# Graph attention with residual norm: attend matmuls over 64 rows of one graph, in turn in the two row halves, instead of 128 rows

**Profile.** One profiled execution on the slowest core, in us unless ns is written; L12 is line 12 of the kernel. 1 busy time (PEld: TensorE's weight loads), 2 busy tenths in 40 slices (PEclk: granted clock), 3 DMA queues, 4 the chain that ended last, 5 costly groups with the idle time before them and its releaser, 6 DMA issues.

```text
span 1685.7 us, 21596 instructions
## 1 busy us (share of the span) xinstructions
PE 1667.2 (99%) x7808; PEld 1397.8 (83%) x7808; DVE 836.6 (50%) x1456; ACT 656.7 (39%) x1105; POOL 35.4 (2%) x69
## 2 busy tenths in 40 slices
PE   8999999999999999999999999999999999999997
PEld 7888888888888888888888888888888888888885
DVE  5224717355371735537173553717355371735536
ACT  5222615234161523516152351615335161533515
POOL 0000000000000000000000000000000000000000
PEclk9999999999999999999999999999999999999998
DMA  5112212113021210302121030212103021220301
GB/s 215 38 63 100 91 51 88 65 35 118 12 90 50 85 68 30 123 12 90 50 84 68 25 128 12 90 50 81 72 25 128 12 90 50 78 75 25 115 1 63
DMA packets 46102, 115.66 MB, mean 69 GB/s; under 512 B 5120, under 2 KB 7168, under 8 KB 46080
## 3 DMA queue, kind: packets, MB, share of 16 engines
q1 hardware_dynamic: 46080, 115.36, 19.5%
HBM read 81.79 MB, written 33.55 MB: 68 GB/s over the span
## 4 chain that ended last, share of the span: by engine, by line
PE 98%; DVE 1%; issue 1%; ACT 0%; DMA 0%; POOLq 0%; POOL 0%; SPq 0%; DVEq 0%
PE psum L255 29%; PE psum L256 29%; PE psum L257 29%; PE psum L311 4%; PE psum L309 4%; PE psum L341 3%; ACT gathered L416 0%; DMA raw_wk<-wk_t 0%; DVE rows_a L555 0%; DVE stats L558 0%; DVE v_split L454 0%; DVE rows_b L572 0%; DVE rows_c L572 0%; DVE wk_lo L454 0%; DVE rows_b L555 0%
## 5 line engine op out<-in xcount | busy, mean ns | idle before, releaser
L255 PE MATMUL psum<-xt_hi,m_hi 128*128 128x512 f32 x1024 | 399.6, 390 | 0.0
L256 PE MATMUL psum<-xt_lo,m_hi 128*128 128x512 f32 x1024 | 399.5, 390 | 0.0
L255 PE MATMUL psum<-wv_hi,xt_hi 128*128 128x512 f32 x1024 | 398.8, 389 | 0.0
L256 PE MATMUL psum<-wv_lo,xt_hi 128*128 128x512 f32 x1024 | 398.7, 389 | 0.0
L257 PE MATMUL psum<-xt_hi,m_lo 128*128 128x512 f32 x1024 | 398.3, 389 | 0.0
L257 PE MATMUL psum<-wv_hi,xt_lo 128*128 128x512 f32 x1024 | 398.3, 389 | 0.0
L454 DVE TENSOR_TENSOR yt<-psum,yt 128x512 fp32r<-128x512 f32 x128 | 88.5, 691 | 495.8 <-ACT yt L373 491.3
L416 ACT ACTIVATE gathered<-psum 64x512 f32<-64x512 f32 x512 | 303.4, 593 | 10.4 <-PE psum L341 1.5
L373 ACT ACTIVATE yt<-psum 128x512 fp32r<-128x512 f32 x128 | 76.5, 597 | 569.6 <-PE psum L257 569.2
L454 DVE TENSOR_TENSOR v_split<-psum,v_split 64x512 fp32r<-64x512 f32 x256 | 176.3, 689 | 104.1 <-ACT v_split L373 99.0
L257 PEld LDWEIGHTS psum<-xt_hi,m_lo 128*128 128x128 f32 x1024 | 192.3, 188 | 40.7
(11 more groups left out here) (47 smaller groups left out, 1030.6 us busy)
## 6 DMA issues: line engine op xcount, KB each, us to landing
landing<-x_t SPq DMA_DIRECT2D x128, 256.0 KB, 2.7
rows_a<-x SPq DMA_DIRECT2D x32, 512.0 KB, 3.6
out<-rows_a SPq DMA_DIRECT2D x32, 512.0 KB, 2.7
rows_b<-x SPq DMA_DIRECT2D x16, 512.0 KB, 4.7
rows_c<-x SPq DMA_DIRECT2D x16, 512.0 KB, 4.0
out<-rows_b SPq DMA_DIRECT2D x16, 512.0 KB, 2.8
out<-rows_c SPq DMA_DIRECT2D x16, 512.0 KB, 3.0
raw_wq<-wq_t SPq DMA_DIRECT2D x16, 256.0 KB, 8.2
```

What stands on the lines that cost most here:

```text
L255: nc.tensor.matmul(dst, left[0], right[0], start=first, stop=False)
L256: nc.tensor.matmul(dst, left[0], right[1], start=False, stop=False)
```

**Timings so far.**

| | before |
|---|---|
| time, median of 3 runs (lowest to highest) | 1686.69 us (1686.56 to 1686.75) |
| span of the profiled execution | 1685.7 us |
| TensorE matmul busy | 1667.2 us, 99%, 7808 instructions |
| TensorE weight load busy | 1397.8 us, 83%, 7808 instructions |
| VectorE busy | 836.6 us, 50% |
| ScalarE busy | 656.7 us, 39% |
| GpSimd busy | 35.4 us, 2% |
| chain that ended last | PE 98%, DVE 1%, issue 1% |
| mean granted TensorE clock | 0.997 of full speed |

**Computes.**

```
v = x @ weight                                  # per graph: 64 x 1024
q, k = x @ wq, x @ wk
alpha = max(q @ k^T, 0) * (adj != 0)            # 64 x 64 per graph
alpha = softmax(alpha, axis=1)                  # over n, the rows
x = layernorm(x + alpha @ v)                    # over the 1024 features
```

**Modification.** v is split in place: the high part of a whole 128-row tile goes to one slice of v_split, the low part to the other, each graph staying in its own partitions. The attention's parts stay in their graph's partitions too, and attn loses a dimension. An attend of one half of the columns was two 128-row matmuls, one per graph; it is now four 64-row matmuls, high and low v of each graph summed in PSUM, with the graphs, and so the row halves, in turn. The copies and subtracts that fill v_split and attn become one instruction each over 128 partitions. The output shape of a matmul stays 128 x 512.

```diff
--- before.py
+++ after.py
@@ -85,7 +85,7 @@
         landing = place("landing", [P, 2, 4, P], f32)
         rows_c = place("rows_c", [P, D], f32)
 
-        attn = place("attn", [P, TILES, 2, 2, NODES], f32r)
+        attn = place("attn", [P, TILES, 2, NODES], f32r)
         gathered = place("gathered", [P, 2, D], f32)
         adj_int = place("adj_int", [P, TILES, NODES], i32)
         edge = place("edge", [P, TILES, NODES], f32)
@@ -337,9 +337,10 @@
                 for h in range(2):
                     o = slice(h * H, h * H + H)
                     pe.wait_ge(v_lo_ready, g * 8 + (2 * t + h + 1))
-                    for b in range(2):
-                        last = nc.tensor.matmul(attended[b][:, o], attn[:, t, b, :, :].rearrange("p s n -> p (s n)"),
-                                                v_split[:, t % 2, b, o], start=True, stop=True)
+                    for s in range(2):
+                        for b, rows_b in enumerate(GRAPHS):
+                            last = nc.tensor.matmul(attended[b][:, o], attn[rows_b, t, :, :].rearrange("p s n -> p (s n)"),
+                                                    v_split[rows_b, t % 2, s, o], start=(s == 0), stop=(s == 1))
                     last.then_inc(attended_done, 1)
 
             def group(g, before, more):
@@ -402,8 +403,7 @@
                 act.wait_ge(v_done, g * 8 + (2 * t + h + 1))
                 if h == 0:
                     wait(act, attended_done, g * 8 + (2 * t - 2))
-                for b, rows_b in enumerate(GRAPHS):
-                    high(v_split[rows_b, t % 2, b, h * H:(h + 1) * H], proj[h][rows_b, :]).then_inc(v_hi_ready, 1)
+                high(v_split[:, t % 2, 0, h * H:(h + 1) * H], proj[h]).then_inc(v_hi_ready, 1)
 
             def gather(g, t):
 
@@ -482,11 +482,8 @@
 
             def v_low(g, t, h):
                 o = slice(h * H, h * H + H)
-                for b in range(2):
-                    dve.wait_ge(v_hi_ready, g * 16 + (4 * t + 2 * h + b + 1))
-                    last = low(v_split[GRAPHS[1 - b], t % 2, b, o], proj[h][GRAPHS[b], :],
-                               v_split[GRAPHS[b], t % 2, b, o])
-                last.then_inc(v_lo_ready, 1)
+                dve.wait_ge(v_hi_ready, g * 8 + (2 * t + h + 1))
+                low(v_split[:, t % 2, 1, o], proj[h], v_split[:, t % 2, 0, o]).then_inc(v_lo_ready, 1)
 
             STEPS = 6
 
@@ -531,15 +528,9 @@
                     .then_inc(softmax_step, 1)
                 step(g, 6)
                 wait(dve, attended_done, g * 8)
-                for b in range(2):
-                    for half in (b, 1 - b):
-                        last = nc.vector.tensor_copy(attn[GRAPHS[half], :, b, 0, :], score[GRAPHS[b], :, :])
-                last.then_inc(attn_hi_ready, 1)
+                nc.vector.tensor_copy(attn[:, :, 0, :], score[:, :, :]).then_inc(attn_hi_ready, 1)
                 dve.wait_ge(attn_hi_ready, g + 1)
-                for b in range(2):
-                    for half in range(2):
-                        last = low(attn[GRAPHS[half], :, b, 1, :], score[GRAPHS[b], :, :], attn[GRAPHS[b], :, b, 0, :])
-                last.then_inc(attn_ready, 1)
+                low(attn[:, :, 1, :], score[:, :, :], attn[:, :, 0, :]).then_inc(attn_ready, 1)
 
             def residual(g, t):
 
```

**Outcome.** Run time went up by 1.5%.

| | before | after |
|---|---|---|
| time, median (lowest to highest) | 1686.62 us (1686.27 to 1686.75) | 1712.78 us (1712.55 to 1712.88) |
| ratio to before | | 1.0154, 95% interval 1.0142 to 1.0167 |
| span of the profiled execution | 1685.7 us | 1710.8 us |
| TensorE matmul busy, instructions | 1667.2 us, 7808 | 1694.5 us, 8064 |
| VectorE busy | 836.6 us | 705.7 us |

The change makes the kernel 26.2 us slower. VectorE lost 131 us of work and ScalarE 87 us, and TensorE gained 27 us of busy time, about as much as the kernel became longer.

The account below looks back on a forecast made before the run. The prediction took TensorE to bound the kernel. From 1686.7 us it added 13 us for shape changes (0.2 us per attend, 64 times) and took off 1.3 us at the end: 1698 us, range 1685 to 1744.

Parts of the forecast that it names:

- The direction and the bound: Whole kernel: TensorE bounds it at 98% of the span; slower by over 0.2% was given chance 0.65.
- the term that was mis-sized: In and out of each attend: changing between whole-array and half-array work costs 0.2 us per attend, 64 times, 13 us.
- bounds for that term: Twice per attend, 0.16 us of depth and up to 0.19 us of weight load come bare: 20 to 45 us at most.
- The overlap: In each attend, two matmuls in different row halves run together, so it stays four slots of 0.23 us; weight loads allow it.
- The case that the halves run one after the other: In the attends: 256 more slots of 0.227 us add 58 us, 1743 us in all; chance one in five.
- The gain at the end: TensorE's 3.49 us wait before the last attend: one copy and one subtract go, 0.6 + 0.7 = 1.3 us earlier.

**Why the prediction was wrong.**

**The direction and the bound were right.** The forecast said that TensorE bounds the kernel without a pause around the change, so that the work taken off ScalarE and VectorE would buy nearly nothing and anything added to TensorE would show in full. VectorE lost 131 us of busy time and ScalarE 87 us, and the kernel went from 1686.62 to 1712.78 us.

**The main cause, and the term that was mis-sized.** The forecast named the change between whole-array and half-array work as what is left once the matmuls of the two row halves overlap. It took 0.2 us for it per attend (the attention matmuls of one tile), 13 us in all, and so came to 1698 us. It is 0.44 us per attend: from the product ahead of an attend to the third behind it, 2.03 us pass after the change and 1.59 passed before. 64 times 0.44 is 28 us. Each attend now makes TensorE go from 128-row to 64-row matmuls and back. Each of the two changes costs about 0.2 us: the first matmul of the new shape starts 0.32 to 0.33 us behind the last of the old one, where an ordinary distance of starts, a slot, is 0.227, and the second follows only after another 0.34 us. The weight load of the first matmul starts together with it and not a slot ahead. With only the attend matmuls of the changed kernel taken back to 128 rows, everything else kept, it took 1684.36 us. With 64-row matmuls alone put into the kernel before, half as many as in the change and none in pairs, it took 1714.20 us against 1686.82, 0.43 us per attend. With 47 attends of the changed kernel cut in two, which adds 47 visits to the half-array shape and no matmul, it took 1732.60 us, 0.42 us for each visit more; the same cut in the kernel before made no difference (1687.22 us). And with 96 rows in place of 64 the kernel before took 1688.96 us, so it is the half-array shape that costs and not the missing rows. The Trainium skill has a rule on this in TensorEngine Tiling (Array Packing), Key Properties: changing the tiling mode, not just the tile, drains TensorE. The traces agree that each change costs time, 0.2 us each way here; that the time is a drain they do not show by themselves.

The forecast had bounds for that term, 0.16 us of pipeline depth and 0.19 us of weight load for each change, 20 to 45 us in all, and then took 13 us, less than the lower one. No row stood behind that discount. The size lay inside the bounds: 0.2 us for a change is between 0.16 and 0.35, and 28 us between 20 and 45. That the loss is made up of those two parts is not shown. Had the sum kept to them, with both ways in and out paid, it would have been at least 1686.7 + 20 - 1.3 = 1705.4 us.

**The overlap was right.** The forecast took it that matmuls in different row halves run together, so that eight cost four slots, and that the weight loads allow it, since the score matmuls, each with a load, follow each other every 0.12 us. After the change, past the long first step of an attend, the pairs follow each other every 233 to 235 ns, against a slot of 227, and both of a pair start within 4 ns. The case that the halves run one after the other, put at 1743 us, did not come. It was the wrong thing to give the weight of the upper range to: the loss was at the edges of the attend, not in it.

**The gain at the end was undersized.** The forecast took one copy and one subtract off the last attend's wait, 1.3 us. The wait fell from 3.49 to 1.27 us with whole-array matmuls on the new layout, 2.2 us. Before, the second half's subtracts waited not for its copies, which had ended 1.25 us earlier, but behind VectorE's residual work for the tile before. So its saved copy gave nothing, while the first half's copy and subtract and its own subtract did: 0.6 + 2 x 0.7 = 2.0 us. Net: 64 x 0.44 - 2.2 = 26 us, and 26.2 was measured.

**Left open.** Whether TensorE waits for the array to run empty and then loads, or the load is merely not taken ahead, these traces don't tell: both start at the same moment. Nor do they tell the load's part from the matmul's, as the two change shape together. It makes no difference to the count of changes.

**What to carry to other kernels.**

On a kernel that TensorE bounds, count how often the stream of matmuls changes between whole-array and half-array shapes, not only how many slots the small matmuls need: each change cost 0.2 us here, nearly a whole 512-column matmul, and the eight paired matmuls, in four slots as the four whole ones before, saved TensorE nothing to pay for it. If both shapes are needed, put the small matmuls together in few visits. Where the work allows a contraction over 96 rows, that cost 0.03 us an attend here in place of 0.43; other numbers of rows were not run. The layout half of the change, one instruction over 128 partitions for two to four over 64 each, in v's copies and subtracts and in the attention's parts, took 218 us off the busy time of ScalarE and VectorE together, but off the path that is worth only the 2.5 us that showed with the whole array.

**What the runs showed of the hardware that was not expected.**

- Matmuls in different row halves need not stand next to each other in the program. With both matmuls of one graph first and then both of the other, the kernel took 1712.35 us against 1712.78 in turn, and the eight matmuls of an attend still took four slots. In program order they would have needed five, so the other half's first matmul, 7 ns behind the first of all, started past one that waited for its own half. The Trainium skill, TensorE: Matmul & The Clock Gate, The mechanism, has matmuls start strictly in program order. This run differs from that across row halves, and the measurement decides.
- A contraction over 96 rows was not quite free between 128-row matmuls: 1688.96 us against 1686.81, 0.03 us an attend. Why is open.
